# A value product in 64-row tiles, ahead of each pair's scores, in a three-stage transformer block

### What does this kernel compute?

```python
# x (32, 64, 256); ctx = ctx_512[:, :64] under the causal mask; everything float32
x = x + xattn(layernorm(x), ctx)       # stage 1: 16 heads of 16; k and v are made from 64 columns of ctx
x = x + attn(layernorm(x))             # stage 2, below
x = x + bitlinear_mlp(x)               # stage 3: rounded activations, three-valued weights

def attn(x):                           # H 16 heads, HKV 4 groups, HD 128, G = 4 heads to a group
    q = (x @ Wq).reshape(b, n, H, HD).transpose(0, 2, 1, 3)
    k = (x @ Wk).reshape(b, m, HKV, HD).transpose(0, 2, 1, 3)
    v = (x @ Wv).reshape(b, m, HKV, HD).transpose(0, 2, 1, 3)
    q, k = q * cq + rotate_half(q) * cq, k * ck + rotate_half(k) * ck
    k, v = jnp.repeat(k, G, axis=1), jnp.repeat(v, G, axis=1)
    attn = softmax(einsum('bhnd,bhmd->bhnm', q, k) * scale)      # 64 queries x 64 keys
    out = einsum('bhnm,bhmd->bhnd', attn, v)                     # the value product
    return out.transpose(0, 2, 1, 3).reshape(b, n, H * HD) @ Wo
```

### What does the change do?

The value product reads `v_sb`, which holds the two batches of a tile one above the other, and takes 64 rows for each batch: one call makes both batches of two tiles, the upper batches into one PSUM bank and the lower ones into the other, and it stands in front of the pair's scores. The two evacuations of its result are ordered by batch half instead of by tile and stand in front of the exponentials. In stage 1 the context and its weights are loaded twice, into rows 0 to 63 and 64 to 127, and the key and value projections use the upper and the lower 64 rows in turn. Key groups 2 and 3 of chunk 0 are made in pairs 2 and 3 of stage 2 instead of at the end of stage 1. The transposes of the output projection of the chunk before move behind the transposes of pair 3's probabilities; so do a value projection of chunk 0 and a query projection. The zeroing of `vpad` and of the lower halves goes.

```diff
@@ TensorE, stage 2 @@
-            def weight_v(c, g, t):
+            def weight_v(c, g, s):
                 pe.wait_ge(p2_pe, c * PAIRS + 2 * g + 2)
...
-                if t >= 2 or g >= 1:
-                    pe.wait_ge(p2_ol, (c * AG + g) * CT + t - 1)
-                for e in range(2):
-                    last = nc.tensor.matmul(psum[:, 4 + t % 2, e * 2 * P:(e + 1) * 2 * P],
-                                            vpad[:, e, t, g * AD:(g + 1) * AD], pT2[:, g % 2, t, :],
-                                            start=True, stop=True, skip_group_check=True)
+                if s >= 1 or g >= 1:
+                    pe.wait_ge(p2_ol, (c * AG + g) * CT + 2 * s)
+                for t in (2 * s, 2 * s + 1):
+                    for e in range(2):
+                        rows = slice(e * SQ, (e + 1) * SQ)
+                        last = nc.tensor.matmul(psum[:, 4 + e, (t % 2) * 2 * P:(t % 2 + 1) * 2 * P],
+                                                v_sb[rows, t, g * AD:(g + 1) * AD], pT2[rows, g % 2, t, :],
+                                                start=True, stop=True, skip_group_check=True)
                 last.then_inc(p2_o, 1)
...
+                    for b, g, s in attended(c, i, first):
+                        weight_v(b, g, s)
                     pe.wait_ge(p2_qe, c * AH + 2 * i + 2)
...                                     # scores, early output projections, first query projection
-                    for b, g, t in attended(c, i, first):
-                        weight_v(b, g, t)
+                    turned = first and i == 3
+                    if first and i == 3:
+                        k_front_2(c, 3)
                     if i == PAIRS - 1 and more:
                         k_front_2(c + 1, 1)
-                    elif i < PAIRS - 1:
+                    elif i < PAIRS - 1 and not turned:
                         project_q(c, 2 * i + 3)
+                    if first and i == 2:
+                        k_front_2(c, 2)
...
-                    if i == 3 and not first:
-                        transpose_y(c - 1)
...                                     # transposes of the probabilities
+                    if turned:
+                        project_q(c, 2 * i + 3)
+                    if i == 3 and not first:
+                        transpose_y(c - 1)
@@ TensorE, stage 1 @@
             def k_front(c, banks=2):
...
-                    last = nc.tensor.matmul(bank(banks + m), xwk[:, m * P:(m + 1) * P], ctx_c[:, :],
+                    rows = slice(m * L, (m + 1) * L)
+                    last = nc.tensor.matmul(bank(banks + m), xwk[rows, m * P:(m + 1) * P], ctx_c[rows, :],
                                             start=True, stop=True)
...                                     # v_front: batches of the two halves in turn, in the same way
                     if j >= 2 and not more:
...
-                        k_front_2(0, 2 * j - 4, banks=2)
-                        k_front_2(0, 2 * j - 3, banks=2)
+                        k_front_2(0, j - 2, banks=2)
@@ ScalarE @@
-                act.dma_start(ctx_c[0:L, :], ctxT[:, bass.ds(c * CR, CR)]).then_inc(s_ctx, 16)
+                for r in range(2):
+                    act.dma_start(ctx_c[r * L:(r + 1) * L, :], ctxT[:, bass.ds(c * CR, CR)]).then_inc(s_ctx, 16)
...                                     # the weights xwk and xwv twice too
             def v_front(c, j):
                 act.wait_ge(p2_v, c * CT + j + 1)
-                for e in range(2):
-                    rows = slice(e * SQ, (e + 1) * SQ)
-                    last = nc.scalar.copy(vpad[rows, e, j, :], psum[rows, j % 2, :])
-                last.then_inc(p2_ve, 1)
+                nc.scalar.copy(v_sb[:, j, :], bank(j % 2)).then_inc(p2_ve, 1)
...
                 for i in range(PAIRS):
+                    for b, g, s in attended(c, i, first):
+                        evacuate_o(b, g, s, 0)
+                        evacuate_o(b, g, s, 1)
                     act.wait_ge(p2_sh, c * PAIRS + i + 1)
                     nc.scalar.activation(s2_sb, s2_sb, ACT.Exp).then_inc(p2_e, 1)
...
-                    for b, g, t in attended(c, i, first):
-                        evacuate_o(b, g, t)
@@ VectorE, stage 2 @@
-                    if filled:
+                    weighted = attended(c, i, first)
+                    if not filled:
+                        for b, g, s in weighted:
+                            o_low(b, g, s, 0)
+                    else:
                         evacuate_q(c, 2 * i + 2)
...                                     # wait for exp, sum, reciprocal, product, evacuate_q(2i + 2)
-                    for b, g, t in weighted[:1]:
-                        o_low(b, g, t)
+                    for b, g, s in weighted:
+                        if filled:
+                            o_low(b, g, s, 0)
+                        o_low(b, g, s, 1)
...
                         evacuate_q(c, 2 * i + 3)
...
-                    for b, g, t in weighted[1:]:
-                        o_low(b, g, t)
                     if i == 3 and not first:
                         update_residual(c - 1)
```

More of the change, by code:

```diff
@@ L144, in build @@
             kT = sb2("kT", [P, AG, CR])
-            vpad = sb2("vpad", [P, 2, CT, AG * AD])
+            v_sb = sb2("v_sb", [P, CT, AG * AD])
             oT_hi = sb2("oT_hi", [P, 2, GH, CR], F32R)
@@ L176, in build @@
         s_fpiece = sem("mlp_slice_loaded")
-        s_lower = sem("lower_halves_zero")
         s_power = sem("scalars_set")
         s_kzero = [sem(f"block_diagonal_k_zero{i}") for i in range(2)]
-        s_vzero = sem("padded_v_zero")
         s_vone = sem("block_diagonal_v_steps")
@@ L298, in attended, with o_rows @@
             if i < 2:
-                return [] if first else [(c - 1, AG - 1, 2 * (i % 2) + k) for k in range(2)]
-            return [(c, i // 2 - 1, 2 * (i % 2) + k) for k in range(2)]
+                return [] if first else [(c - 1, AG - 1, i % 2)]
+            return [(c, i // 2 - 1, i % 2)]
+        def o_rows(t, g, s, e):
+            rows = t[:, g % 2, :, :].rearrange("p h (s t e q) -> p s e t h q", s=2, t=2, e=2)
+            return rows[:, s, e, :, :, :]
         def projected(c, i, first):
@@ L442, in _ @@
             pool.wait_ge(p1_s, TILES)
-            nc.gpsimd.memset(vpad[SQ:P, 0, :, :], 0.0).then_inc(s_vzero, 1)
-            nc.gpsimd.memset(vpad[0:SQ, 1, :, :], 0.0).then_inc(s_vzero, 1)
-            pool.wait_ge(s_vzero, 2)
             inv_root(1, CHUNKS - 1, 2 * CHUNKS)
@@ L483, in load_ctx @@
             def load_ctx(c):
-                act.dma_start(ctx_c[0:L, :], ctxT[:, bass.ds(c * CR, CR)]).then_inc(s_ctx, 16)
+                for r in range(2):
+                    act.dma_start(ctx_c[r * L:(r + 1) * L, :], ctxT[:, bass.ds(c * CR, CR)]).then_inc(s_ctx, 16)
             load_ctx(0)
-            act.dma_start(xwk[0:L, :], x_wkT).then_inc(s_wk, 16)
+            for r in range(2):
+                act.dma_start(xwk[r * L:(r + 1) * L, :], x_wkT).then_inc(s_wk, 16)
             act.dma_start(ident[:, :], c_ident).then_inc(s_ident, 16)
-            for m in range(KD):
-                act.dma_start(xwv[0:L, :].rearrange("p (r m c) -> p m r c", r=2, m=KD)[:, m, :, :],
-                              x_wvT[:, m * P:(m + 1) * P].rearrange("l (r c) -> l r c", r=2)).then_inc(s_wv, 16)
+            for h in range(2):
+                for m in range(KD):
+                    act.dma_start(xwv[h * L:(h + 1) * L, :].rearrange("p (r m c) -> p m r c", r=2, m=KD)[:, m, :, :],
+                                  x_wvT[:, m * P:(m + 1) * P].rearrange("l (r c) -> l r c", r=2)).then_inc(s_wv, 16)
             for dst, src in ((causal, c_causal), (cosq, c_cosq), (cosk, c_cosk)):
@@ L589, in v_front, with evacuate_o @@
                 act.wait_ge(p2_v, c * CT + j + 1)
-                for e in range(2):
-                    rows = slice(e * SQ, (e + 1) * SQ)
-                    last = nc.scalar.copy(vpad[rows, e, j, :], psum[rows, j % 2, :])
-                last.then_inc(p2_ve, 1)
[L595 to L599, removed]
+                nc.scalar.copy(v_sb[:, j, :], bank(j % 2)).then_inc(p2_ve, 1)
+            def evacuate_o(c, g, s, e):
+                act.wait_ge(p2_o, (c * AG + g) * 2 + s + 1)
+                nc.scalar.copy(o_rows(oT_hi, g, s, e),
+                               bank(4 + e).rearrange("p (t h q) -> p t h q", t=2, h=GH)).then_inc(p2_oh, 1)
             def evacuate_yT(c):
@@ L692, in _ @@
             for j in range(CT):
-                evacuate_o(CHUNKS - 1, AG - 1, j)
+                evacuate_o(CHUNKS - 1, AG - 1, j // 2, j % 2)
             phase_3(0, [-1])
@@ L705, in _ @@
         def _(dve):
-            nc.vector.memset(xwk[L:P, :], 0.0)
-            nc.vector.memset(xwv[L:P, :], 0.0)
-            nc.vector.memset(ctx_c[L:P, :], 0.0).then_inc(s_lower, 1)
             nc.vector.memset(round_bias[:, :], ROUND)
@@ L818, in phase_1 @@
                     if j >= 2 and not more:
```

(107 more changed lines are left out.)

### What did one profiled run look like?

The page is one execution under the profiler, slowest core; times in us unless marked ns, Lnnn a source line. Parts: engine busy times, 40 slices in busy tenths (PEclk is TensorE's granted clock), DMA queues, the critical chain, the costliest instruction groups (busy, mean ns, idle before and its releaser), DMA issues.

```text
span 558.6 us, 10091 instructions
## 1 busy us (share of the span) xinstructions
PE 515.3 (92%) x4120; PEld 399.8 (72%) x4128; DVE 376.0 (67%) x790; ACT 239.3 (43%) x350; POOL 183.9 (33%) x144
## 2 busy tenths in 40 slices
PE   4579989889999999999999999999999999798995
PEld 2347766567778888888888888888888887555553
DVE  7754777676667765447766447766546774799994
ACT  2253655554153231333231332321432324599995
POOL 5153455552204999931000000000000331355630
PEclk9897999999999999999999999999999999999999
DMA  8542425141000111100000000000000000000101
GB/s 249 107 109 67 101 54 148 48 126 39 1 2 1 58 38 58 48 1 2 0 1 1 1 0 2 1 1 1 1 0 1 2 1 0 1 19 30 39 29 39
DMA packets 22942, 19.96 MB, mean 36 GB/s; under 512 B 11056, under 2 KB 19056, under 8 KB 22896
## 3 DMA queue, kind: packets, MB, share of 16 engines
q1 hardware_dynamic: 20192, 15.08, 10.2%
q10 hardware_dynamic: 2704, 4.23, 2.5%
HBM read 15.11 MB, written 2.10 MB: 31 GB/s over the span
## 4 chain that ended last, share of the span: by engine, by line
PE 71%; DVE 18%; ACT 5%; issue 3%; DMA 2%; POOL 0%; ACTq 0%; POOLq 0%
PE psum L1041 15%; PE psum L1043 14%; PE psum L1042 14%; PE psum L1250 10%; PE psum L346 6%; PE psum L1347 5%; DVE hid L909 3%; DVE hn L739 2%; PE psum L1104 2%; PE psum L1124 2%; DMA ctx_c<-ctxT 2%; DVE sc_sb L800 2%; DVE rowf L916 2%; DVE small L798 1%; DVE rowf L959 1%
## 5 line engine op out<-in xcount | busy, mean ns | idle before, releaser
L414 POOL TENSOR_TENSOR rstd<-veps,power 128x4 f32<-128x4 f32 (+1 forms) x12 | 14.9, 1243 | 254.2 <-DVE mv L734 246.7
L669 ACT ACTIVATE sc_sb<-sc_sb 128x512 f32<-128x512 f32 x32 | 20.2, 632 | 113.1 <-DVE sc_sb L975 113.1
L786 DVE TENSOR_TENSOR qT_sb<-psum,cosq 128x512 f32<-128x512 f32 x64 | 44.0, 688 | 31.2 <-PE psum L1043 31.2
L1250 PE MATMUL psum<-pT_sb,vpad 128*128 128x256 f32 x256 | 60.4, 379 | 0.0
L597 ACT CAST oT_hi<-psum 128x512 fp32r<-128x512 f32 x64 | 37.5, 585 | 49.0 <-PE psum L1250 49.0
L1041 PE MATMUL psum<-hT_hi,wq_hi 128*128 128x512 f32 x128 | 55.8, 436 | 1.3 <-ACT vpad L592 1.3
L1041 PE MATMUL psum<-oT_hi,wo_hi 128*128 128x512 f32 x128 | 55.5, 433 | 0.9 <-DVE xres L879 0.9
L1250 PEld LDWEIGHTS psum<-pT_sb,vpad 128*128 128x128 f32 x256 | 48.5, 189 | 7.7
L973 DVE TENSOR_REDUCE small<-psum 128x8 f32<-128x512 f32 x32 | 22.0, 689 | 44.7 <-PE psum L1347 44.7
L1043 PE MATMUL psum<-oT_lo,wo_hi 128*128 128x512 f32 x128 | 50.7, 396 | 0.0
L1042 PE MATMUL psum<-oT_hi,wo_lo 128*128 128x512 f32 x128 | 50.6, 395 | 0.0
(11 more groups left out here) (135 smaller groups left out, 1111.5 us busy)
## 6 DMA issues: line engine op xcount, KB each, us to landing
xres<-x SPq DMA_DIRECT2D x4, 512.0 KB, 9.0
stage<-a_wq SPq DMA_DIRECT2D x8, 256.0 KB, 3.7
kbd<-kraw SPq DMA_DIRECT2D x64, 32.0 KB, 2.2
wgv<-f_wgvT ACTq DMA_DIRECT2D x4, 512.0 KB, 4.5
stage<-a_wo SPq DMA_DIRECT2D x8, 256.0 KB, 3.4
stage<-f_wgvT SPq DMA_DIRECT2D x8, 256.0 KB, 2.5
out<-xres SPq DMA_DIRECT2D x16, 128.0 KB, 1.7
wdown<-f_woutT ACTq DMA_DIRECT2D x4, 256.0 KB, 4.9
```

Of the source, the lines that this page charges most:

```text
L786: nc.vector.tensor_tensor(qT2[:, h % 2, :, :], bank(h % 2).rearrange("p (b k) -> p b k", b=CB), per_batch(cosq), ALU.mult).then_inc(p2_qe, 1)
L1250: last = nc.tensor.matmul(psum[:, 4 + t % 2, e * 2 * P:(e + 1) * 2 * P], vpad[:, e, t, g * AD:(g + 1) * AD], pT2[:, g % 2, t, :], start=Tr ...
```

### What were the times without the change?

| | before |
|---|---|
| median of 3 runs | 560.72 us (559.79 to 561.08) |
| the profiled execution's own time | 560.41 us |
| its span | 558.6 us |
| TensorE (PE) busy | 515.3 us, 92% |
| weight loads (PEld) busy | 399.8 us, 72% |
| VectorE (DVE) busy | 376.0 us, 67% |
| ScalarE (ACT) busy | 239.3 us, 43% |
| GpSimd (POOL) busy | 183.9 us, 33% |
| DMA | 19.96 MB, mean 36 GB/s |

### What did the forecast say?

TensorE was taken as the bound where the change acts, busy 278.28 of 280 us. From 560.7 us: 25 less for tiles, 7 more for softmax, 4 less in stage 1, 538.7; looser waits made it 538, range 529 to 548.

### Did it help?

Faster: a run takes 2.4% less time than it did.

The changed kernel took 546.96 us, the median of 4 runs (546.33 to 548.29), against 560.65 us before: a ratio of 0.9761 with a 95% interval of 0.9737 to 0.9784, 13.7 us less. Its profiled execution took 547.47 us, with a span of 545.7 us.

What follows compares the result with a forecast made beforehand.

Steps and rivals of the forecast that it cites:

- The main cause: Value product in stage 2: new tiles use half the rows each and overlap two-fold with some loss, 25 us less.
- a call at 0.95 us: Value product of one pair, 8 records: from about 1.7 us to 0.95, 32 times 0.78, 25 us less.
- The place in front of the scores: Stage 2: less work left to cover each pair's softmax; stalls give back 7 us in all.
- Softmax coming into the open: Stage 2: softmax no longer fully covered, 5 us in pair 4 of later chunks and another 2 us elsewhere.
- pair 4 of three chunks: Later chunks of stage 2: residual update, about 3.5 us on VectorE, delays the maximum; 1.6 us stall, three times, 5 us.
- Chunk 0 was forecast with the chunk borders: Stage 2: pair 3 of the first chunk and the chunk borders give another 2 us of stall.
- The ordinary pair: Stage 2: three projections of six products, 4.2 us, barely enough to cover 3.8 us of softmax.
- Stage 1: 4 us forecast: Key and value projections, 9.5 and 7.9 us: halving gives 8 us, counted as 4 for idle TensorE and doubled loads.
- the delay: Start of stage 1: doubled loads may delay the first product; no separate size given.
- the 8.8 us for DMA: Start of stage 1: the first product was said to wait 8.8 us for DMA already before the change.

### Why was the prediction right in direction and too large?

Forecast were 538 us, 22.7 us less than before, with a range of 529 to 548; measured were 546.96 us, 13.7 us less, at the edge of the range. The tiles were forecast to give too much, and so was stage 1; that the time still lies in the range is in part luck, because the softmax was forecast to cost too much.

**The main cause holds.** The kernel is faster because the value product no longer multiplies zeros: its two batches take 64 rows of TensorE each and run at once. With the tiles alone in the kernel before, it took 546.83 us, all of the gain, about 1 us of it through the simpler copy of the values; with the tiles alone undone in the changed kernel, it took 568.24 us, 21.3 us more. In stage 2 TensorE was busy 84.9 of 85.2 us a chunk, so what left it left the time. The Trainium skill, TensorEngine Tiling (Array Packing), Key Properties, says that different tiles can load weights and multiply in parallel; the trace agrees, with records that begin in twos every 0.216 us where single ones did before, and eight weight loads of 0.19 us within 0.73 us.

**The term that was mis-sized: a call at 0.95 us.** A call is one pair's value product, 8 records; there are 32. I read its cost from stage 1's score products, where four tiles overlap, added some loss, and forecast a saving of 0.78 us a call (1.73 to 0.95), 25 us in all. The overlap is complete: four pairs of records at 0.216 us are 0.86 us. What I left out is the change of tile shape. When TensorE turns from 128x128 products to 64x128 ones, the first starts 0.10 us late, and the second pair follows after 0.32 us instead of 0.216; leaving the shape costs about as much again. That the shape is the cause is a comparison within the traces: in the same place the product of 128 rows had neither of the two. A call between 128x128 products thus costs 1.27 us, and one in front of the scores 1.06. Busy time of TensorE fell by 4.8 us in chunk 1 (84.87 to 80.09), 0.60 us for each of eight calls, and by 0.65 us a call in chunks 2 and 3. For 30 calls that is some 19 us. The last two lie in the tail, which gave 0.7 us in all: in the last pair TensorE now waits 0.9 us for softmax, and 0.5 us before the last call for VectorE to be done with its bank. This term alone is short by some 6 us. The same page of the Trainium skill says that changing the tiling mode drains TensorE. The trace agrees, with 0.10 us in front of the first product and the first weight load no longer under the product before it.

**The place in front of the scores** was forecast only as a cost. It also gives: the scores, in tiles of 128x64, change the shape anyway, so a call next to them pays one change less. With the tiles alone chunk 1 took 81.9 us, in the changed kernel 81.0, and with the call put back behind in the changed kernel 82.1; chunk 2 took 81.9, 80.5 and 82.1. That is 1 to 1.5 us a chunk, after the softmax waits are paid. Chunk 0 takes it back: it took 67.4 us with the tiles alone and 75.5 in the changed kernel, while stage 2 begins only 4.6 us earlier there, and that is why the whole change is no faster than the tiles alone.

**Softmax coming into the open: right mechanism, too large.** I took 5 us for pair 4 of three chunks, where the update of the residual holds VectorE back before it can take the row maximum. The waits are there and are 2.7 us together; this row is TensorE's in the changed kernel from 218 to 446 us (total, times, longest):

```profile
PE psum L349 <- DVE sc_sb L983: 2.7, 3, 0.9
```

Chunk 0 was forecast with the chunk borders at 2 us; TensorE's idle time in its first pairs went from 2.1 to 4.4 us. Up to the last pair of stage 2 idle time grew by 4 us, and that pair adds its 0.9: about 5 us, not 7. The ordinary pair stays covered, as forecast: its three projections, 4.2 us, were just enough for 3.8 us of softmax, and no other pair in that stretch has such a wait.

**Stage 1: 4 us forecast, about 1 found.** Stage 2 does begin 3.9 us earlier, but 2.8 us of this (two key groups of six products at 0.23 us) is work that was only moved and comes back in stage 2. The rest of the stage gave 3.0 us, and the start took 1.9 of them. With the loads doubled, the first weights come at 10.0 us instead of 6.6, but the first query product begins only 0.35 us later, at 16.65 us (0.9 to 1.5 us later in the four other kernels with doubled loads); most of the 1.9 us is that eight query products then run at the low clock, 0.43 us apart instead of 0.23. With the tiles alone, where no load is doubled, seven of them ran at the low clock too. With stage 1's part undone the kernel took 549.13 us, 2.2 us more, of which 1.7 us is again clock. I had named the delay as a risk and then charged nothing definite for it. I had also misread the wait before: of the 8.8 us for DMA the first product waited 6.6, and two later ones the other 2.2.

**The clock was in no term.** The changed kernel's profiled execution lay at 1.2 GHz for 17.1 us before its last microseconds, the one before for 10.2; one of these stretches, 3.4 us, fell into chunk 0 of stage 2, where before had none, and cost up to 1.7 us. The kernel before varies as much by itself: seven runs took 557.55 us at a mean granted clock of 0.995 and 559.8 to 561.94 at 0.983 to 0.985, and seven others 557.31 us at 0.991 to 565.60 at 0.977. Whether the change has a part in it is not shown.

Together, by the spans: the start, up to the first row maximum, 1.9 lost; stage 1 and its end 5.8 gained; chunk 0 of stage 2 4.4 lost (moved key groups 2.8, waits 2.3, clock 1.7 and the next chunk's first call, which now stands before the row maximum that ends the window, 1.1, against six cheaper calls, 3.6); the later chunks 12.8 gained; the tail 0.7 gained, with that call gone from it. That is 13.0 us, the 12.9 of the spans within rounding.

What stays open: whether the key groups' move and the stage 1 part are worth anything by themselves. Both, undone, gave times 1.8 and 2.2 us higher with overlapping intervals; between runs of the same mean clock the differences are 0.3 to 1.5 us and about 1.2 us. With the tiles alone the kernel was as fast as with everything, which says that the other parts together are worth nothing that these runs can tell.

### What carries over to other kernels?

A product whose contraction is half zeros is worth splitting into row tiles when TensorE is the bound: two tiles ran fully at once, in both orders that were run, each writing a PSUM bank of its own (no run has them in one bank). Charge for each change of tile shape (here about 0.2 us to enter or leave one) and put calls of odd shapes beside each other. When work is taken out from behind a softmax, add up what is left to cover it, and count moved work on both sides before calling an earlier mark a gain.

### What did the runs show of the hardware that was not expected?

- Two row tiles seem to take products out of the program's order with regard to each other: with both upper-row products first, two records still began together in every call, 13 ns apart where they were 7 ns apart with the rows in turn, and the second pair only 0.32 us later. The call took no longer. Which rows a record has is inferred.
- A change from 128x128 to 64x128 tiles delayed the first product by 0.10 us and spread the first two passes to 0.32 us instead of 0.216; the first weight load began with its product (267.48 us) and not 0.23 us ahead of it (328.95 for a product at 329.18).
- Loading the context (128 KB) and its key weights (64 KB) twice at the start moved the first product from 6.62 to 10.02 us, with 2 MB of rows under way on the other queue. In the five kernels with doubled loads it began at 9.78 to 10.19 us, in the three others at 6.62 to 7.65. The first query product moved less, from 16.30 us to 16.65, and to 17.2 to 17.8 in the other four.
